# Attention of both blocks as one pipeline with other lags, and experts with five products on eight slots

## The edit

Attention: both blocks are one pipeline of 64 images, and `step` gets the image that stands at each lag from `image`, or, for work of one block only, from `of_block`. The lags go from -1 to 6: the normed input is transposed at -1, q and k are made at 0, the scores for the maximum and v at 1, the transposed scores, exponentials and value products at 2, the output's transpose and projection at 3, the residual and the statistics behind it at 4 (and the logits), the expert choice at 5, the placing and the scatter at 6. The order of the work on every engine changes with it. Value products go to `ps_v`, logits and ranks to `ps_o`.

Experts: the 192 features lie as 128 and 64 rows, the 64 doubled to 128, so that a first-layer product is five matmuls and no longer six; the bias has rows of its own. Eight slots of rows, 28 tiles written out (registers are loaded for four tiles at a time), the doubled 64 columns fetched by a second DMA, and no `tick` on GpSimd before a send.

```diff
-        def pipeline(eng, step, lags, split=None, drain=True):
+        def pipeline(eng, step, turn, split=None):
+            for n in range(-1, FRONT):
+                step(0, n, n % 2, n)
...
+            step(0, IMAGES - 2, 0, IMAGES - 2)
+            turn()
+            step(0, IMAGES - 1, 1, IMAGES - 1)
+            for n in range(TAIL + 2):
+                step(1, n, n % 2, n)
...
+        def image(b, n, known, lag):
+            if known is None:
+                return b, n - lag
+            at = b * IMAGES + known - lag
+            return divmod(at, IMAGES) if 0 <= at < BLOCKS * IMAGES else None
+        def of_block(b, n, known, lag, wanted):
+            found = image(b, n, known, lag)
+            return found[1] if found and found[0] == wanted else None
```

The experts:

```diff
-SLOTS = 4
+SLOTS = 8
+LISTS = 4
...
-            body(0, 0)
-            with eng.Fori(1, TILES // SLOTS - 1) as quad:
-                body(quad, None)
-            body(TILES // SLOTS - 1, TILES // SLOTS - 1)
+            for first in range(0, TILES, LISTS):
...
+                for u in range(LISTS):
+                    j = first + u
+                    step(j, j % SLOTS, j // SLOTS, j, values[u * each:(u + 2) * each])
...
-                sp.dma_start(picked[:, u], by_two(t["routed"][bass.ds(row[0], WIDE), :])).then_inc(picked_in[u], 16)
+                rows = t["routed"][bass.ds(row[0], WIDE), :]
+                sp.dma_start(picked[:, u, :, 0:ROW], by_two(rows)).then_inc(picked_in[u], 16)
+                sp.dma_start(picked[:, u, :, ROW:], by_two(rows[:, META + KX:ROW])).then_inc(picked_in[u], 16)
...
-                pool.wait_ge(ticked, j + 1)
...
-                tt(tick[:, :], minus_one[0:1, :], eps[0:1, :], ALU.mult).then_inc(ticked, 1)
...
-                        steps = [(w, x, c) for c in range(CHUNKS) for w in range(2) for x in range(2 - w)]
-                        for i, (w, x, c) in enumerate(steps):
-                            k = KC + 1 - c
+                        steps = ((0, 0, x_hi[:, p, 0]), (0, 0, x_lo[:, p]), (1, 0, x_hi[:, p, 0]),
+                                 (0, 1, x_both[:, p]), (1, 1, x_ones[:, p]))
+                        for i, (w, c, x) in enumerate(steps):
+                            k = x.shape[0]
```

More of the change, by code:

```diff
@@ L61 @@
 EARLY = IMAGES - 6
-LAG = 3
+FRONT = 6
+TAIL = 6
 ATTN_LOADS = 16 * (4 * BLOCKS + 1)
@@ L70 @@
 LISTED = TILES + 1
+KX = 128
+TOP_K = DIM - KX
+BIAS_CUT = 16
 A_SCALE = 16.0
@@ L390, in body @@
                     loaded = nc.values_load_multi_w_load_instructions(
-                        table[0:1, bass.ds(quad * (SLOTS * each), (SLOTS + 1) * each)], engines=(eng.engine,),
+                        table[0:1, first * each:(first + LISTS + 1) * each], engines=(eng.engine,),
                         min_val=0, max_val=max(most), skip_runtime_bounds_check_because=bounded)[1]
@@ L725, in normalize, with step @@
                                      bias=nmr_b[:, i], scale=rstd_b[:, i]).then_inc(inner_ready, 1)
[L727 to L729 removed]
+            def step(b, n, p, known):
+                count = lambda lag: b * IMAGES + n - lag + 1
+                if (b, known) == (1, 5):
                     act.wait_ge(norms_ready, 2)
[L731 to L732 removed]
+                scores = ps_s[0:SEQ, :, 0:GROUPS * SEQ].rearrange("k r (g q) -> k r g q", g=GROUPS)
+                if image(b, n, known, 2):
+                    act.wait_ge(st_ps, count(2))
+                    nc.scalar.activation(p_hi[:, p], scores, ACT.Exp, scale=HEAD ** -0.5 / A_SCALE ** 2)
+                if image(b, n, known, 3):
+                    act.wait_ge(oT_ps, count(3))
+                    nc.scalar.copy(oT[0:KC, 0], ps_o[0:KC, 0:CHUNKS * SEQ].rearrange("k (c s) -> k c s", c=CHUNKS))\
+                        .then_inc(oT_hi_ready, 1)
+                if image(b, n, known, 2):
+                    if image(b, n, known, 3):
+                        act.wait_ge(p_lo_ready, count(3))
+                    nc.scalar.activation(probs[:, :, :, :], scores, ACT.Exp, scale=HEAD ** -0.5 / A_SCALE ** 2)\
+                        .then_inc(p_ready, 1)
+                if image(b, n, known, -1):
+                    if (b, known) == (0, IMAGES - 1):
+                        act.wait_ge(norms_ready, 1)
+                    normalize(*image(b, n, known, -1), 1 - p)
+                i = of_block(b, n, known, 4, 1)
+                if i is not None:
+                    act.wait_ge(root_t, 4 * i + 4)
+                    nc.scalar.activation(xh[:, p], inner[:, i, :], ACT.Identity,
+                                         bias=nmr_s[:, p], scale=rstd_s[:, p]).then_inc(xh_ready, 1)
+                if image(b, n, known, 0):
+                    act.wait_ge(qk_ps, count(0))
+                    nc.scalar.copy(hi[:, p], ps_q[:, 0:2 * GROUPS * SEQ]
+                                   .rearrange("k (a g s) -> k a g s", a=2, g=GROUPS)).then_inc(qk_ready, 1)
+                j = of_block(b, n, known, 5, 1)
+                if j is not None:
+                    act.wait_ge(gap_ready, j + 1)
+                    nc.scalar.activation(egap[:, 1 - p], gap[:, 1 - p], ACT.Exp).then_inc(egap_ready, 1)
+                if i is not None:
+                    act.wait_ge(tT_ps, i + 1)
+                    src = ps_o[0:KC, 0:CHUNKS * SEQ].rearrange("k (c s) -> k c s", c=CHUNKS)
+                    for c in range(CHUNKS):
+                        last = nc.scalar.activation(tT[0:KC, c], src[:, c], ACT.Identity,
+                                                    bias=affine[:, 1, 1, c:c + 1], scale=affine[:, 1, 0, c:c + 1])
+                    last.then_inc(tT_ready, 1)
+                if j is not None:
+                    if not isinstance(j, int) or j >= 2:
+                        act.wait_ge(scattered[1 - p], 16 * (j - (1 - p)))
+                    act.wait_ge(kept, j + 1)
+                    for k in range(TOP):
+                        last = nc.scalar.activation(rows[:, 1 - p, k, META:ROW], inner[:, j, :], ACT.Identity,
+                                                    bias=nmr_t[:, j], scale=rstd_t[:, j])
+                    last.then_inc(rows_filled, 1)
+                if image(b, n, known, -1):
+                    act.wait_ge(aT_ps, count(-1))
@@ L733, in step @@
                     src = ps_a[0:KC, 0:CHUNKS * SEQ].rearrange("k (c s) -> k c s", c=CHUNKS)
-                    if block == 0:
-                        nc.scalar.copy(aT[:, p, 0], src).then_inc(aT_hi_ready, 1)
+                    if image(b, n, known, -1)[0] == 0:
+                        nc.scalar.copy(aT[:, 1 - p, 0], src).then_inc(aT_hi_ready, 1)
                     else:
@@ L749, in step @@
[L749 to L757, removed]
@@ L770, in step @@
-                if block and runs(known, 4):
-                    i = n - 4
-                    if known is None or known >= 6:
-                        act.wait_ge(scattered[p], 16 * (i - p))
-                    act.wait_ge(kept, i + 1)
-                    for k in range(TOP):
-                        last = nc.scalar.activation(rows[:, p, k, 0:DIM], inner[:, i, :], ACT.Identity,
-                                                    bias=nmr_t[:, i], scale=rstd_t[:, i])
-                    last.then_inc(rows_filled, 1)
@@ L789, in split, with turn @@
                 nc.scalar.activation(w2_parts[:, e, 0], w2_whole[:, :, :], ACT.Copy, scale=W_SCALE).then_inc(hi_ready, 1)
-            for b in range(BLOCKS):
-                if b:
-                    act.wait_ge(route_in, 16 * ROUTE_LOADS)
-                    act.wait_ge(norms_ready, 1)
-                normalize(b, 0, 0)
-                pipeline(act, lambda n, p, known: step(b, n, p, known), lag_of(b), None if b else split, drain=b == 1)
+            def turn():
+                act.wait_ge(route_in, 16 * ROUTE_LOADS)
+                nc.scalar.activation(b1_16[:, 0], b1_in[:, :], ACT.Copy, scale=W_SCALE).then_inc(b1_hi_ready, 1)
@@ L798, in _ @@
+            pipeline(act, step, turn, split)
             act.wait_ge(tables, 1)
@@ L1024, in step @@
-                if alive(block, known, 2):
-                    dve.wait_ge(oT_hi_ready, n + base - 1)
+                found = image(b, n, known, 4)
+                if found:
+                    block, i = found
+                    dve.wait_ge(pr_ps, count(4))
+                    to = (stream, inner)[block][:, i, :]
+                    stt(out=to, in0=ps_o[0:SEQ, 0:DIM], scalar=1 / A_SCALE, in1=to,
+                        op0=ALU.mult, op1=ALU.add).then_inc(att_done, 1)
+                    dve.wait_ge(att_done, count(4))
@@ new lines, in step @@
+                i = of_block(b, n, known, -1, 0)
+                if i is not None and (not isinstance(i, int) or i >= 2):
+                    dve.wait_ge(norm_ready, i - 1)
+                m = of_block(b, n, known, 5, 0)
+                if m is not None:
+                    dve.wait_ge(stats_t, count(5))
```

(129 more changed lines are left out.)

498 lines of the change are left out of this document (172 added, 326 removed).

## The computation

```python
h = tok_ref(x, gamma, beta, W, b)                    # shifted patches, layer norm, product
h = concatenate([h, txt], axis=1)                    # 32 images x 81 tokens x 192
h = h + attn_ref(_layernorm(h), w_qkv, w_proj, b_proj)        # first block
h = h + ffn_ref(_layernorm(h), ...)

def ffn_ref(x, ...):
    x = x + attention(layernorm(x, ln1_g, ln1_b))    # second block
    t = layernorm(x, ln2_g, ln2_b).reshape(-1, d)
    logits = t @ gate_w.T + gate_b
    top_val, top_idx = top_k(logits, 2)
    cw = softmax(top_val) scattered to (T, 8)
    for e in range(8):
        he = gelu(t @ w1[e].T + b1[e], approximate=False)     # 192 -> 768
        out = out + cw[:, e:e + 1] * (he @ w2[e].T + b2[e])   # 768 -> 192
    return x + out
```

## Baseline

| | us |
|---|---|
| median of three runs | 1053.76 |
| profiled execution, its own time | 1057.49 |
| its span in the trace | 1055.7 |
| TensorE busy | 869.3 (82%) |
| VectorE busy | 707.1 (67%) |
| ScalarE busy | 467.5 (44%) |
| GpSimd busy | 454.8 (43%) |

### Its profile

The page is one execution under the profiler, slowest core; times in us unless marked ns, Lnnn a source line. Parts: engine busy times, 40 slices in busy tenths (PEclk is TensorE's granted clock), DMA queues, the critical chain, the costliest instruction groups (busy, mean ns, idle before and its releaser), DMA issues.

```text
span 1055.7 us, 28770 instructions
## 1 busy us (share of the span) xinstructions
PE 869.3 (82%) x10148; PEld 780.6 (74%) x10149; DVE 707.1 (67%) x2286; ACT 467.5 (44%) x918; POOL 454.8 (43%) x801
## 2 busy tenths in 40 slices
PE   7872887687889997988888889889861899999993
PEld 7772776677778886777777778778751699999993
DVE  6485667766766664668888878878875465656561
ACT  1141344434443333355555555555542355555552
POOL 1021533433433346255556456456463044444343
PEclk9985555555555555555555555555555699999997
DMA  8881021121100000000000000001005033333332
GB/s 269 241 193 35 21 81 45 51 84 45 52 0 0 0 1 1 2 2 11 10 28 14 10 28 14 10 11 31 10 15 153 15 52 57 51 54 49 55 51 26
DMA packets 30154, 49.61 MB, mean 47 GB/s; under 512 B 5585, under 2 KB 22548, under 8 KB 30076
## 3 DMA queue, kind: packets, MB, share of 16 engines
q1 hardware_dynamic: 17431, 37.83, 12.8%
q0 software_dynamic: 11136, 9.55, 6.5%
q10 hardware_dynamic: 1541, 1.62, 0.5%
HBM read 34.26 MB, written 13.50 MB: 45 GB/s over the span
## 4 chain that ended last, share of the span: by engine, by line
PE 37%; issue 23%; POOL 21%; DVE 9%; DMA 5%; ACT 2%; SPq 1%; POOLq 1%; DVEq 0%; ACTq 0%
PE ps_s L1432 10%; POOL p_lo L582 10%; PE ps_q L1311 6%; PE ps_q L1447 4%; PE ps_o L1447 3%; POOL routed L648 3%; DVE mpad L1063 2%; PE ps_o L1320 2%; PE ps_v L1327 2%; POOL rstd_s L619 1%; PE ps_a L1356 1%; PE ps_v L1227 1%; POOL stream L628 1%; DMA pixT<-in_pixT 1%; POOL rstd L574 1%
## 5 line engine op out<-in xcount | busy, mean ns | idle before, releaser
L582 POOL TENSOR_TENSOR p_lo<-probs,p_hi 81x243 f16<-81x243 f32 x256 | 164.7, 674 | 178.2 <-ACT probs L752 177.2
L1311 PE MATMUL ps_q<-aT,w_qk 96*128 96x81 f16 x2304 | 169.5, 271 | 40.4 <-DVE aT L1006 26.4
L1311 PEld LDWEIGHTS ps_q<-aT,w_qk 96*128 96x128 f16 x2304 | 158.3, 145 | 52.8 <-DVE aT L1006 29.8
L1432 PE MATMUL ps_s<-xs,w 97*128 97x256 f16 (+1 forms) x1008 | 121.4, 281 | 6.8 <-DVE xs L1184 4.8
L1371 PE MATMUL ps_q<-values,p_hi 81*81 81x33 f16 x768 | 110.4, 224 | 12.7 <-POOL p_lo L582 8.6
L1371 PEld LDWEIGHTS ps_q<-values,p_hi 81*81 81x81 f16 x768 | 106.0, 173 | 16.9 <-POOL p_lo L582 9.2
L1432 PEld LDWEIGHTS ps_s<-xs,w 97*128 (+1 forms) x1008 | 99.9, 100 | 24.0 <-issue 9.0
L1373 PE MATMUL ps_q<-values,p_lo 81*81 81x17 f16 x768 | 108.2, 211 | 0.0
L1373 PEld LDWEIGHTS ps_q<-values,p_lo 81*81 81x81 f16 x768 | 103.3, 175 | 0.0
L1188 DVE TENSOR_TENSOR hs<-h,hs 128x512 f16<-128x512 f32 x84 | 55.4, 685 | 64.5 <-ACT hs L814 64.5
L663 POOL DMA_INDIRECT out<-ys,picked x56 | 87.0, 1553 | 17.8 <-issue 17.7
(11 more groups left out here) (220 smaller groups left out, 1925.6 us busy)
## 6 DMA issues: line engine op xcount, KB each, us to landing
w_whole<-in_e SPq DMA_DIRECT2D x16, 576.0 KB
pixT<-in_pixT SPq DMA_DIRECT2D x16, 392.0 KB, 9.1
pix<-in_pix SPq DMA_DIRECT2D x16, 360.0 KB
picked<-routed SPq DMA_DIRECT2D x28, 194.0 KB, 2.4
w_center<-in_w_center SPq DMA_DIRECT2D x5, 576.0 KB, 6.5
out<-stream SPq DMA_DIRECT2D x4, 486.0 KB
routed<-padding SPq DMA_DIRECT2D x9, 194.0 KB, 5.2
w_qk<-in_qk SPq DMA_DIRECT2D x2, 576.0 KB
```

Of the source, the lines that this page charges most:

```text
L582: last = tt(p_lo[:, p, r], probs[:, r], p_hi[:, p, r], ALU.subtract)
L1311: last = pe.matmul(ps_q[:, (a * GROUPS + g) * SEQ:(a * GROUPS + g + 1) * SEQ], w_qk16[:, block, w, c, a, g, :], aT[:, p, x, c, :], start=( ...
L1432: last = pe.matmul(bank[:, m * WIDE:(m + 1) * WIDE], w1[0:k, bass.ds(first + at, 128)], xs[0:k, p, x, c, :], start=(i == 0), stop=(i == le ...
```

## Timing with the edit

The kernel now needs 3.5% more time.

| | before | after |
|---|---|---|
| median, us | 1054.26 (4 runs) | 1091.05 (4 runs) |
| ratio to before | | 1.0351, interval 1.0321 to 1.038 |
| span of the profiled execution, us | 1055.7 | 1088.7 |

The changed kernel is slower by 36.8 us. Cut at four events that both traces have, the 33.0 us by which the spans differ come from these stretches. (An image begins here where ScalarE casts its q and k to f16, the tile `hi`; the counts are VectorE's `cnt`, made when the last image is routed.)

A forecast was written before the change was run, and what follows sets the result against it. The prediction took TensorE's work to bound the experts and a ring of waits to pace attention. It summed 1053.8 - 19 (experts) + 13 (second block) - 8 (turn) to about 1040 us, between 983 and 1085.

The forecast's parts named there:

- the ring of the second block: Second attention block: a new cycle of waits, scores through routing, maximum and projection to the next scores, would set the pace.
- The experts lose 0.66 us a tile and some 19 us in all: Expert stage, TensorE-bound: 30 products for 36 save 0.66 us for each of 28 tiles, 18.5 us, perhaps 1 more.
- The list: Second block's predicted cycle: scores, exponential, output's split, routing, maximum, transposes, value products, logits, ranks, projection; estimated at 11.8 us.
- This ring takes 11.8 us: Second block: estimated time per image, 0.5 us more than before for 27 images, plus 13 us.
- The 3.6 us: Second block: VectorE's whole routing ahead of the maximum, priced from the kernel before, its mask at 558 ns.
- The strongest case for a slowdown: Attention: TensorE idles 2 us per image; second block 34 us more, first 11 more, 1072 us; slower overall had 0.32.
- The first block stays at 10 us an image: First attention block: GpSimd's norm now stands ahead of the low parts; about 10 us per image, as before on average.
- The turn between the blocks saves a fill and a drain, 8 us: Between the two attention blocks: one pipeline loses a fill and a drain, about 8 us less.

## Afterwards

### Why the prediction was wrong

The main cause of the slowdown is a collision between VectorE and GpSimd that the new order puts on the ring of the second block. With VectorE's routing ahead of the maximum, the last operations before it fall into the 2.45 us in which GpSimd makes the low parts of the probabilities, and four of them take 2.61 us there in place of 0.93 us. TensorE then waits 2.06 us an image for the maxima, and a step takes 12.58 us, before 11.34 us. Two runs show it. With the order left alone and three quarters of GpSimd's low parts left out in the second block, the kernel took 1061.2 us, 29.8 us less than the changed kernel, and its second block 347.4 us, before 350.0. With the placing alone moved out of that time it took 1047.4 us, 43.7 us less, at 10.93 us a step; this takes the placing's own 1.0 us off the ring as well. What is left of the slowdown is the drain and the first block.

The prediction was 1040 us. Of the 47 us between its sum and the traces, 18 lie in the first block with the turn behind it, 16.5 in the drain, 10 in the second block and 2 in the experts.

Point by point:

- *The experts lose 0.66 us a tile and some 19 us in all.* Right in its mechanism, and somewhat too large. TensorE fills this stage before and after, and the stage has become shorter by the sixth product. With this part alone put into the kernel before, the time fell by 12.5 us (8 to 17 by its interval); in the traces, the stretch from the counts to the end falls by 16 us there and by 17 us in the changed kernel; about 1 us of the gain is given back ahead of the first tile. The traced execution of the kernel before was itself some 4 us above its median.
- *A new ring closes in the second block, from the scores through the output's split, the routing and the maximum to the value products and the projection.* Right in the main: the timeline of the changed kernel goes round this way, and moving the routing off it takes 38.7 us. The list left out two operations, as the next point tells.
- *This ring takes 11.8 us.* Here the prediction failed: a step took 12.58 us. The stretch between the output's split and the maximum was put at the routing alone, 3.6 us. In the changed kernel it is 4.24 us (653.19 to 657.43 us): the routing takes 2.98 us, and `k_low` and `q_high`, which stood behind the maximum before and stand ahead of it now, take 1.26 us. The prediction's list has no term for these two. Of the 4.24 us, 1.68 us are the collision with the low parts. The 3.6 us held a collision too, another one: in the kernel before, the mask (558 ns) ran beside the low parts, while in the changed kernel, beside GpSimd's one-column operations, it takes 171 ns. So the routing was priced with delays that belong to its place and not to its operations, and what would come to stand beside the low parts instead was not asked. The 0.64 us between 3.6 and 4.24 are most of the 0.78 us missed; the 11.8 us were not broken down further, so that the other terms cannot be compared.

Two lines of VectorE and one of GpSimd from the kernel before show the older collision:

```profile
646.30 0.54 DVE L958 TENSOR_TENSOR mask<-iota,chosen 81x16 f32<-81x16 f32 x1
646.87 0.55 DVE L961 TENSOR_TENSOR hits<-mask 81x8 f32<-81x8 f32 x1
...
646.14 2.45 POOL L582 TENSOR_TENSOR p_lo<-probs,p_hi 81x243 f16<-81x243 f32 x4
```

There it cost 1.3 us an image (mask, hits, placed and chosen). TensorE waited for the maxima in only two of nine images, 1.2 us in all (600 to 700 us), so that little of it came through, as far as the list of waits shows.

- *The strongest case for a slowdown: 12.6 us a step, 1072 us.* Its step is what the second block did, and TensorE is idle for 2 us an image, as it said; that a collision would make it so was not in it. Its total missed. It charged the second block 34 us, where 23.4 were measured, as the first eight steps, most of them without routing, went by 4.6 us faster than before; it counted on 8 us at the turn, and it lacked the drain.
- *The first block stays at 10 us an image, with GpSimd's norm as its new pace.* Failed. The mean rose from 10.1 to 10.4 us, 10.3 us in all, and the norm has little part in it: with the norm put behind the low parts the kernel took 1088.0 us, 3.1 us less. The loss lies in the eight pairs of images in which VectorE splits an expert's weights (23.34 us, before 21.42 us on average: 15.3 us in all); the first four steps, in which the pipeline fills, are 7.1 us shorter than before. In such a pair the split stands ahead of the residual of the image, and TensorE's transposes of the next output wait 4.9 us for that residual, as the list of waits of the changed kernel shows for 110 to 300 us; before, TensorE waited 3.2 us on average in such a pair, for the low part of its input. No run moved the split, so this is read from the traces.

```profile
PE ps_o L1300 <- DVE stream L1009: 34.4, 7, 4.9
```

- *The turn between the blocks saves a fill and a drain, 8 us.* Failed: the longest step at the turn was 15.1 us and is 14.4 us. The drain behind the last image, which the prediction put at nothing, went from 30.5 us to 47.0 us. An image now goes through one more step from its q and k to its place, and each step of the drain still makes the whole round: at 820 us, with no image behind it, TensorE waits 2.16 us for the maxima of the last one.

```profile
820.34 0.67 PE L1348 MATMUL ps_a<-ident,mpad 81*128 81x81 f32 x3 [2.16 <-DVE mpad L1070]
```

With the whole routing moved behind the maximum the drain was 44.5 us, with the placing moved ahead 46.9 us, with one low part of four 44.2 us, so that the collision has little part in it. That it hangs on the number of steps is argued from the traces; a pipeline with fewer lags was not tried. The drain and the first block are also why the kernel with the placing moved (1047.4 us), whose step of 10.93 us is 0.4 us shorter than before, is still 8 us slower than the kernel before with the experts' part of the change alone (1039.3 us).

The Trainium skill, page "SBUF — State Buffer", section "Who interferes with whom", says that VectorE and GpSimd share a pair of SBUF ports, that casts and tensor-scalar operations in a mode with two ports and operations with two inputs in SBUF contend for it with an operation of GpSimd that reads SBUF, and that the loser is blocked for the other's whole instruction. The traces agree on the low parts: a cast of 81 x 2 elements takes 0.62 us beside low parts of 0.64 us each and 0.16 us without, and the maximum, which reads PSUM, takes 1.17 us beside them, in the kernel with the placing moved, and 1.16 us behind them. They do not agree for every operation of GpSimd: the mask of the changed kernel, with two inputs in SBUF, lies, by the spans of the trace, inside GpSimd's 0.57 us operation on one column in all eight images of 600 to 700 us and takes 0.17 us. The measurement decides: here GpSimd's operations on many columns delay VectorE, and that one does not.

### What to carry to other kernels

A duration in a profile belongs to an operation and its neighbours on the other engine: where 81 x 2 or 81 x 8 elements take half a microsecond and usually take 0.16, look at what GpSimd does at that time, and price the operation from a place where it runs undisturbed. When the order is changed, list every operation that the new ring holds, the short ones too, and ask which operations of VectorE will stand beside GpSimd's long ones, and keep those off the ring that sets the step. More lags buy slack in the steady state and cost steps at the end, each of them as long as a full round: here the drain grew by 16.5 us, while the first steps of the two blocks won 7.1 and 4.6 us. Price the drain too.

### What the runs showed of the hardware

Beside the low parts VectorE's operations lose about the same time whatever their size, so that small ones suffer most. A 16-bit tensor-scalar of 128 x 243 elements went from 341 to 743 ns beside the low parts, and one of 81 x 2 elements from 165 to 570 ns, 0.4 us in both, with each low part at 642 ns. The low parts were not slowed by it: four of them took 2.45 us in the changed kernel and in the one with the placing moved (639 ns each). An operation of GpSimd on one column, of 571 ns, did not slow the mask that ran inside it (171 ns).
